# Loads of 1280, 1024 and 512 words, with the first 655 KB block issued ahead of the small ones, in a graph layer with layer norm

## The chip, the cores and the metric

The kernel runs on 8 NeuronCores of one Trainium2 chip, in two dies of four cores. Each core computes 1250 of the 10000 output rows on its own, and no core talks to another. The metric is device time in microseconds (us) of the slowest core. The engines of a core are TensorE (PE in the profile, PEld for its weight loads), VectorE (DVE), ScalarE (ACT), GpSimd (POOL) and SyncE (SP), which issues nearly all transfers; 16 DMA engines of the core carry them out.

## What is computed

Cut to what matters:

```python
def reference(x, adj, item_feat, W_item, b_item, W_user, b_user):
    h = item_feat @ W_item.T + b_item          # (10000, 128)
    b = x @ W_user.T + b_user                  # (10000, 128)
    y = x + relu(adj @ h + b)                  # adj is (10000, 10000), fp32
    m = mean(y, axis=-1); v = mean((y - m) ** 2, axis=-1)
    return (y - m) / sqrt(v + 1e-5)
```

Nearly all the work is `adj @ h`. Each core reads its 1250 rows of `adj`, 50 MB, once, and all of `item_feat`, 5 MB.

## The kernel before

**Products.** The contraction runs over 10000 items: 78 blocks of 128 items and a rest of 16. The blocks are put in 21 groups (`GROUPS`): group 0 is the rest, group 1 has two blocks, groups 2 to 20 have four each. For each group PE first makes `h` (`h_of`, L396) from a piece of `items`, DVE adds the bias (`h_add`, L529), ACT rounds it to `h_hi` (L474), and DVE makes the remainder `h_lo` (L537). The adjacency is likewise split in two: ACT rounds `raw` to `adj_hi` (`split`, L485) and DVE makes `adj_lo` (`rest`, L545). PE then adds three products, `h_lo*adj_hi`, `h_hi*adj_hi` and `h_hi*adj_lo` (`sum_unit`, L417), into PSUM accumulators of 498, 496 and 256 output rows (`RANGES`). The third product alone needs `adj_lo`.

**Units.** ACT, DVE and PE work through 87 units in one fixed order. In the body (groups 0 to 16, units 0 to 62) a unit is one block with all 1250 rows: one cast of 1250 words, nine matmuls. In the tail (groups 17 to 20, units 63 to 86) a unit is two blocks with the rows of one range: units 63 to 70 are for range 0 (996 words), 71 to 78 for range 1 (992 words), 79 to 86 for range 2 (512 words), six matmuls each. So each range can be finished while the next one is summed: `residual` (DVE L553), `centre_rows` (PE L438), `spread` (ACT L491, L496) and `normalise` (DVE L561, L566) of a finished range are put between later units.

**Loads.** `raw` is a ring of 20000 words on each of 128 partitions, filled in laps: laps 0 to 3 hold the body and lap 4 the tail. It is loaded in chunks (`CHUNKS`, made by `cut` in `lay_out_chunks`), each a contiguous piece of DRAM with one row for each partition. A unit may start when every chunk that it touches has landed. A chunk of 2048 words is 1.05 MB, one of 1280 words 655 KB, one of 1024 words 524 KB, one of 512 words 262 KB. There are 53 chunks. SP issues chunks, pieces of `items` (L326) and the block `user_side` (L351) in one stream, ordered by the loop over chunks at L344. Chunk c is held back (L334) until DVE is done with the units that lay in its place, and with the first unit of chunk c - 16, since 16 semaphores are used in turn (`LOADS`). A piece of `items` goes out when a chunk of its group is out, and from the fourth on when PE has used the piece that lay in its slot.

Of the kernel before, what the change touches and what calls it, by code (L numbers as in the profile page):

```python
# [28 lines left out]
P = 128  # L29
# [24 lines left out]
LINE = 64  # L54
LAP_BLOCKS = 16
LAP = LAP_BLOCKS * ROWS
PIECE = 2048

BODY_UNIT = 1
TAIL_UNIT = 2  # L60
# [40 lines left out]
def cut(at, end, sizes):  # L101

    cuts = []
    while at < end:
        size = min(sizes[min(len(cuts), len(sizes) - 1)], end - at)
        if end - at - size < PIECE // 4:
            size = min(end - at, PIECE + PIECE // 4) if len(cuts) >= len(sizes) - 1 else size
        cuts.append((at, size))
        at += size
    return cuts  # L110


def lay_out_chunks():

    chunks, dram = [], 0

    def add(lap, at, words, parts):
        nonlocal dram
        pitch = -(-words // LINE) * LINE
        chunks.append(Chunk(lap, at, words, parts, pitch, dram))  # L120
        dram += parts * pitch

    add(0, UNITS[0].at, ROWS, REST)
    for lap in range(LAPS):
        end = max(u.at + u.words for u in UNITS[1:] if u.lap == lap)
        if lap == 0:
            cuts = cut(0, end, [1280, 1280, PIECE])
        elif lap < TAIL_LAP:
            cuts = cut(0, end, [PIECE])
        else:  # L130
            cuts, at = [], 0
            for s, (_, rows) in enumerate(RANGES):
                n = rows * TAIL_GROUPS * GROUP_BLOCKS
                last = s == len(RANGES) - 1
                cuts += cut(at, at + n, [1024, 1024, 1024, 512, 512] if last else [PIECE])
                at += n
        for at, words in cuts:
            add(lap, at, words, P)
    return chunks, dram


CHUNKS, ADJ_WORDS = lay_out_chunks()


# [54 lines left out]
def stage_of_piece(i):  # L199

    return next(c for c, gs in enumerate(H_IN) if ITEM_PIECES[i][0] in gs)
# [11 lines left out]
def group_words(g):  # L213

    _, blocks, parts = GROUPS[g]
    return blocks * parts
# [21 lines left out]
def build(nc, adj_t, item_t, item_consts, user_consts, out):  # L238
    ctx = ExitStack()
    with ctx:  # L240
# [76 lines left out]
        def _(sp):  # L317
            def load_items(i):

                if i >= ITEM_SLOTS:  # L320
                    first, n = ITEM_PIECES[i - ITEM_SLOTS]
                    sp.wait_ge(h_product, first + n)
                first, n = ITEM_PIECES[i]
                words = sum(group_words(g) for g in range(first, first + n))
                at = P * sum(group_words(g) for g in range(first))
                sp.dma_start(items[:, i % ITEM_SLOTS, 0:words],  # L326
                             item_t[at:at + P * words].rearrange("(p w) -> p w", p=P)
                             ).then_inc(item_loaded[i % ITEM_SLOTS], 16)
# [9 lines left out]
                sp.dma_start(raw[0:chunk.parts, chunk.at:chunk.at + chunk.words], src[:, 0:chunk.words]  # L338
                             ).then_inc(raw_loaded[c % LOADS], 16)

            sp.dma_start(item_side[:, :], item_consts).then_inc(item_side_loaded, 16)  # L341
            load_items(0)
            loaded = 1
            for c in range(len(CHUNKS)):  # L344


                while loaded < len(ITEM_PIECES) and c and stage_of_piece(loaded) <= GROUP_OF_CHUNK[c - 1]:
                    load_items(loaded)
                    loaded += 1
                if GROUP_OF_CHUNK[c] == X_GROUP and GROUP_OF_CHUNK[c - 1] < X_GROUP:  # L350
                    sp.dma_start(user_side[:, :], user_consts).then_inc(user_side_loaded, 16)  # L351
                load_chunk(c)
# [112 lines left out]
        def _(act):  # L465
# [32 lines left out]
                last.then_inc(std_ready, 1)  # L498


            act.wait_ge(eps_ready, 1)
            nc.scalar.activation(std[:, 0, 0:1], eps_col[:, 0:1], ACT.Sqrt)
            for g in range(H_FIRST):
# [143 lines left out]
```

## Time and profile before

| | us |
|---|---|
| median of 3 runs | 185.9 (185.21 to 186.14) |
| the profiled execution, its own time | 186.13 |
| its span, slowest core (core 3) | 184.6 |
| spans of all cores | 183.0 to 184.6 |
| PE, PEld, DVE, ACT busy | 172.8, 144.5, 141.3, 111.2 |
| moved by DMA | 56.74 MB, mean 307 GB/s |

The span runs from the first to the last instruction of a core; the execution's own time is 1.5 us longer. A unit of the profile's matmul rows is one matmul, and their ends are modelled, so that a busy PE may in part be one that waits for the next operand. All rows below are of core 3.

### The profile page before, as it was taken

To read this page: it belongs to the slowest core of one execution; us is meant where nothing else is said; L and a number is where in the kernel's file an instruction comes from. 1 tells how busy PE (TensorE), PEld (TensorE's weight loads), DVE (VectorE), ACT (ScalarE), POOL (GpSimd) and SP (SyncE) were. 2 spreads that over 40 slices of the span, in tenths; PEclk is the share of its full clock that TensorE was granted. 3 is DMA by queue.
4 is the path that set the end of the run, shared out by engine and by line. 5 is a ranking of instruction groups with operands and counts; after the bars stand their busy time and mean duration, and the time that the engine had idled before them with its cause. 6 is when DMAs were issued, how large, how long until landed. Compare 5 with 4: busy or idle time off the path is not lost.

```text
span 184.6 us, 2383 instructions; the slowest of 8 cores (183.0 to 184.6 us)
## 1 busy us (share of the span) xinstructions
PE 172.8 (94%) x900; PEld 144.5 (78%) x900; DVE 141.3 (77%) x145; ACT 111.2 (60%) x135; POOL 1.1 (1%) x8
## 2 busy tenths in 40 slices
PE   5899999986999999999999999997999999999981
PEld 1688878864878888888888788885888887688980
DVE  0478497946749779797789788885989986899861
ACT  3363474528566766567284846645775766698821
POOL 2000000000000000000000000000000000000000
PEclk9999999998799999999999999999999999999999
DMA  5999999999999999999999999999999999999210
GB/s 93 284 308 334 328 353 339 342 334 356 329 336 341 341 354 325 338 312 311 359 328 314 336 347 357 343 332 350 339 339 340 321 342 341 336 334 313 81 55 28
DMA packets 10866, 56.74 MB, mean 307 GB/s; under 512 B 1142, under 2 KB 2648, under 8 KB 5736
## 3 DMA queue, kind: packets, MB, share of 16 engines
q1 hardware_dynamic: 10856, 56.60, 92.0%
q8 instruction: 7, 0.11, 0.3%
q14 instruction: 3, 0.02, 0.1%
HBM read 55.96 MB, written 0.64 MB: 307 GB/s over the span
## 4 chain that ended last, share of the span: by engine, by line
PE 46%; DMA 45%; ACT 3%; DVE 3%; SPq 1%; issue 1%
DMA raw<-adj_t 43%; PE acc L417 39%; PE ps_h L396 5%; DMA items<-item_t 3%; ACT adj_hi L485 2%; DVE adj_lo L545 2%; PE ps_y L438 1%; PE acc L429 1%; SPq L326 0%; DVE h_sum L529 0%; ACT squares L491 0%; DVE y L553 0%; DVE o L566 0%; SPq L338 0%; SPq L341 0%
## 5 line engine op out<-in xcount | busy, mean ns | idle before, releaser
L545 DVE TENSOR_TENSOR adj_lo<-raw,adj_hi 128x1250 fp32r<-128x1250 f32 (+4 forms) x87 | 113.1, 1335 | 16.4 <-ACT adj_hi L485 16.1
L485 ACT CAST adj_hi<-raw 128x1250 fp32r<-128x1250 f32 (+4 forms) x87 | 96.0, 1139 | 48.5 <-DMA raw<-adj_t 48.3
L417 PE MATMUL acc<-adj_hi,h_lo 128*128 128x496 f32 (+3 forms) x237 | 63.2, 370 | 3.4 <-ACT adj_hi L485 3.2
L417 PE MATMUL acc<-adj_lo,h_hi 128*128 128x496 f32 (+3 forms) x237 | 62.1, 366 | 0.2
L417 PE MATMUL acc<-adj_hi,h_hi 128*128 128x496 f32 (+3 forms) x237 | 60.8, 360 | 0.0
L417 PEld LDWEIGHTS acc<-adj_hi,h_lo 128*128 128x128 f32 (+1 forms) x237 | 40.7, 195 | 10.8 <-issue 5.6
L417 PEld LDWEIGHTS acc<-adj_lo,h_hi 128*128 128x128 f32 (+1 forms) x237 | 40.6, 195 | 9.5 <-DVE adj_lo L545 3.8
L417 PEld LDWEIGHTS acc<-adj_hi,h_hi 128*128 128x128 f32 (+1 forms) x237 | 40.9, 194 | 6.2
L529 DVE TENSOR_TENSOR h_sum<-ps_h,item_side 128x512 f32<-128x512 f32 (+2 forms) x21 | 13.8, 656 | 16.7 <-PE ps_h L396 16.7
L396 PE MATMUL ps_h<-item_side,items 128*128 128x128 f32 (+1 forms) x158 | 23.7, 299 | 2.1 <-DMA items<-item_t 2.1
L396 PEld LDWEIGHTS ps_h<-item_side,items 128*128 128x128 f32 (+1 forms) x158 | 21.2, 207 | 5.2 <-issue 2.9
L474 ACT CAST h_hi<-h_sum 128x512 fp32r<-128x512 f32 (+2 forms) x21 | 12.4, 591 | 16.5 <-DVE h_sum L529 16.5
L537 DVE TENSOR_TENSOR h_lo<-h_sum,h_hi 128x512 fp32r<-128x512 f32 (+2 forms) x21 | 13.7, 654 | 2.9 <-ACT h_hi L474 2.9
L491 ACT ACTIVATE squares<-ps_y 128x128 f32<-128x128 f32 (+2 forms) x10 | 2.6, 276 | 4.5 <-PE ps_y L438 4.5
L438 PE MATMUL ps_y<-centre,y 128*128 128x128 f32 (+2 forms) x20 | 2.9, 281 | 0.7 <-DVE y L553 0.7
L445 PE MATMUL ps_y<-warm 128*128 128x512 bf16 x5 | 2.3, 629 | 1.2 <-DVE warm L569 1.2
L438 PEld LDWEIGHTS ps_y<-centre,y 128*128 128x128 f32 (+2 forms) x20 | 2.4, 188 | 1.3 <-issue 1.3
L553 DVE SCALAR_TENSOR_TENSOR y<-acc,user_side 128x498 f32<-128x498 f32 (+2 forms) x3 | 1.9, 649 | 1.9 <-PE acc L417 1.9
L429 PE MATMUL acc<-user_side,w_user_res 128*128 128x498 f32 (+2 forms) x6 | 2.3, 512 | 0.0
L445 PEld LDWEIGHTS ps_y<-warm 128*128 128x128 bf16 x5 | 0.6, 135 | 2.0 <-DVE warm L569 1.2
L561 DVE RECIPROCAL rstd<-std 128x3 f32<-128x3 f32 (+3 forms) x5 | 0.6, 154 | 2.0 <-ACT std L496 2.0
L491 ACT ACTIVATION_READ_ACCUMULATOR squares<-ps_y 128x1 f32 (+2 forms) x10 | 2.0, 205 | 0.0
(16 smaller groups left out, 7.8 us busy)
## 6 DMA issues: line engine op xcount, KB each, us to landing
raw<-adj_t SPq DMA_DIRECT2D x39, 1024.0 KB, 25.9
items<-item_t SPq DMA_DIRECT2D x8, 512.0 KB, 24.7
raw<-adj_t SPq DMA_DIRECT2D x2, 784.0 KB, 27.8
raw<-adj_t SPq DMA_DIRECT2D x3, 512.0 KB, 23.9
raw<-adj_t SPq DMA_DIRECT2D x2, 640.0 KB, 7.5
raw<-adj_t SPq DMA_DIRECT2D x1, 1183.0 KB, 28.5
raw<-adj_t SPq DMA_DIRECT2D x1, 927.0 KB, 29.0
raw<-adj_t SPq DMA_DIRECT2D x1, 912.0 KB, 23.9
```

The source lines that it names most:

```text
L396: last = nc.tensor.matmul(ps_h[g % 2][0:parts, b, :], items[:, i % ITEM_SLOTS, at:at + parts], w_item_t, start=True, stop=True)
L417: last = nc.tensor.matmul(acc[s][:, 0:rows], weights[0:unit.parts, h_slot, unit.b0 + b, :], moving[0:unit.parts, at:at + rows], start=not ...
L429: nc.tensor.matmul(acc[s][:, 0:rows], w_user_res[:, :], x_t[:, first:first + rows], start=False, stop=False)
L438: last = nc.tensor.matmul(ps_y[s][0:n, q // P, :], y[:, at:at + n], centre[:, :], start=True, stop=True)
L445: nc.tensor.matmul(ps_y[0][:, :, :], warm[:, 0:P], warm[:, :], start=True, stop=True)
L474: nc.scalar.copy(h_hi[0:parts, g % H_SLOTS, 0:blocks, :], h_sum[0:parts, g % H_SUM_SLOTS, 0:blocks, :]).then_inc(h_hi_ready, 1)
L485: nc.scalar.copy(split_of(adj_hi, u), raw_of(UNITS[u])).then_inc(hi_ready, 1)
L491: last = nc.scalar.activation(squares[0:n, q // P, :], ps_y[s][0:n, q // P, :], ACT.Square, accum_out=sum_sq[0:n, s, q // P:q // P + 1])
L529: nc.vector.tensor_tensor(h_sum[0:parts, g % H_SUM_SLOTS, 0:blocks, :], ps_h[g % 2][0:parts, 0:blocks, :], bias, ALU.add).then_inc(h_sum_r ...
L537: nc.vector.tensor_tensor(h_lo[0:parts, g % H_SLOTS, 0:blocks, :], h_sum[0:parts, g % H_SUM_SLOTS, 0:blocks, :], h_hi[0:parts, g % H_SLOTS ...
L545: nc.vector.tensor_tensor(split_of(adj_lo, u), raw_of(UNITS[u]), split_of(adj_hi, u).bitcast(FP32), ALU.subtract).then_inc(lo_ready, 1)
L553: nc.vector.scalar_tensor_tensor(out=y[:, first:first + rows], in0=acc[s][:, 0:rows], scalar=b_user_col, in1=x_t[:, first:first + rows], o ...
```

## The change

Three edits. `PIECE` becomes 1280 words and is used from the first chunk on in laps 0 to 3, where before only the two first chunks had 1280 words. In lap 4 the chunks of ranges 0 and 1 have 1024 words in place of 2048, and those of range 2 have 512 in place of 1024, 1024, 1024, 512, 512. There are now 87 chunks in place of 53: 63 in place of 40 for the body and 24 in place of 13 for the tail. The bytes and their order are the same. Last, the start: SP issues the first 655 KB chunk (chunk 1), then the 16-row chunk 0, and `item_side` (131 KB) and the first piece of `items` (139 KB) are issued by ACT ahead of its first instruction.

```diff
-PIECE = 2048
+PIECE = 1280
+TAIL_PIECE = 1024
...
         if lap == 0:
-            cuts = cut(0, end, [1280, 1280, PIECE])
+            cuts = cut(0, end, [PIECE])
...
-                cuts += cut(at, at + n, [1024, 1024, 1024, 512, 512] if last else [PIECE])
+                cuts += cut(at, at + n, [TAIL_PIECE // 2 if last else TAIL_PIECE])
...
-            sp.dma_start(item_side[:, :], item_consts).then_inc(item_side_loaded, 16)
-            load_items(0)
-            loaded = 1
-            for c in range(len(CHUNKS)):
+            load_chunk(1)
+            load_chunk(0)
+            load_items(1)
+            loaded = 2
+            for c in range(2, len(CHUNKS)):
...
-                while loaded < len(ITEM_PIECES) and c and stage_of_piece(loaded) <= GROUP_OF_CHUNK[c - 1]:
+                while loaded < len(ITEM_PIECES) and stage_of_piece(loaded) <= GROUP_OF_CHUNK[c - 1]:
...
+            act.dma_start(item_side[:, :], item_consts).then_inc(item_side_loaded, 16)
+            words = sum(group_words(g) for g in range(ITEM_PIECES[0][1]))
+            act.dma_start(items[:, 0, 0:words], item_t[0:P * words].rearrange("(p w) -> p w", p=P)
+                          ).then_inc(item_loaded[0], 16)
             act.wait_ge(eps_ready, 1)
```

On SP at the start of the program, `raw` is the adjacency and `items` the item features. Before:

```order
L341 DMA item_side<-item_consts 128x256
L326 DMA items<-item_t 128x272
L338 DMA raw<-adj_t 16x1250
L326 DMA items<-item_t 128x512
L338 DMA raw<-adj_t 128x1280
L326 DMA items<-item_t 128x512
L338 DMA raw<-adj_t 128x1280
L338 DMA raw<-adj_t 128x2048
```

And now, on SP at the same place:

```order
L340 DMA raw<-adj_t 128x1280
L340 DMA raw<-adj_t 16x1250
L328 DMA items<-item_t 128x512 x2
L340 DMA raw<-adj_t 128x1280 x2
L328 DMA items<-item_t 128x1024
L340 DMA raw<-adj_t 128x1280 x4
```

The large chunk moved from fifth place to first, and the two small loads left SP. They stand on ACT now, at the start of its program:

```order
L505 DMA item_side<-item_consts 128x256
L507 DMA items<-item_t 128x272
L510 ACT_TABLE_LOAD
L510 ACTIVATE std<-eps_col 128x1
L478 CAST h_hi<-h_sum 16x128
```

They moved ahead of the table load, and nothing else changed its place on ACT. On SP at the end of the loads, the tail's chunks before:

```order
L338 DMA raw<-adj_t 128x2366
L338 DMA raw<-adj_t 128x2048 x3
L338 DMA raw<-adj_t 128x1824
L338 DMA raw<-adj_t 128x2048 x3
L338 DMA raw<-adj_t 128x1792
L338 DMA raw<-adj_t 128x1024 x3
L338 DMA raw<-adj_t 128x512 x2
```

And now, in the same place:

```order
L340 DMA raw<-adj_t 128x830
L340 DMA raw<-adj_t 128x1024 x7
L340 DMA raw<-adj_t 128x800
L340 DMA raw<-adj_t 128x1024 x7
L340 DMA raw<-adj_t 128x768
L340 DMA raw<-adj_t 128x512 x8
```

Each tail unit of ranges 0 and 1 now has nearly a chunk of its own, where two units shared one. The work of PE, DVE and ACT on the units is the same, instruction for instruction.

## Rows read from the trace of the kernel before

**Rows 1.** Page: the chain that ended last, shares by engine and by line.
```profile
PE 46%; DMA 45%; ACT 3%; DVE 3%; SPq 1%; issue 1%
DMA raw<-adj_t 43%; PE acc L417 39%; PE ps_h L396 5%; DMA items<-item_t 3%; ACT adj_hi L485 2%; DVE adj_lo L545 2%; PE ps_y L438 1%; PE acc L429 1%; SPq L326 0%; DVE h_sum L529 0%; ACT squares L491 0%; DVE y L553 0%; DVE o L566 0%; SPq L338 0%; SPq L341 0%
```

**Rows 2.** Waits: engine, line and what it waited for: us, times, longest.
```profile
ACT adj_hi L485 <- DMA raw<-adj_t: 48.3, 36, 3.6
```

**Rows 3.** Windows: engines' busy us (instructions), TensorE clock, DMA share, GB/s.
```profile
1.85:3.00 1.15, 1.15 (x4) 0.30 (x2) 0.00 (x0) 0.37 (x2) 0.00 (x0) 1.00 1.48 283
3.00:4.25 1.25, 0.51 (x2) 0.00 (x0) 0.00 (x0) 0.00 (x0) 0.00 (x0) 1.00 0.35 33
4.25:5.00 0.75, 0.33 (x2) 0.14 (x2) 0.00 (x0) 0.00 (x0) 0.00 (x0) 1.00 0.77 179
5.00:8.00 3.00, 2.44 (x11) 1.97 (x10) 1.41 (x4) 1.40 (x3) 0.00 (x0) 1.00 0.95 276
20.00:160.00 140.00, 135.97 (x724) 114.58 (x723) 113.24 (x103) 88.07 (x86) 0.00 (x0) 0.99 1.00 338
```

**Rows 4.** Windows of four stretches whose loads differ in size.
```profile
26.00:38.00 12.00, 11.81 (x67) 9.80 (x65) 9.83 (x10) 6.81 (x7) 0.00 (x0) 1.00 0.99 341
40.00:52.00 12.00, 9.98 (x39) 7.40 (x39) 6.70 (x7) 8.04 (x8) 0.00 (x0) 0.86 0.99 340
72.00:80.00 8.00, 8.00 (x48) 7.05 (x47) 7.01 (x7) 4.63 (x5) 0.00 (x0) 1.00 0.97 324
160.00:170.00 10.00, 9.98 (x48) 7.96 (x48) 9.79 (x13) 8.40 (x18) 0.00 (x0) 1.00 0.98 319
```

**Rows 5.** Page: issues of the large chunks, KB each, us to landing.
```profile
raw<-adj_t SPq DMA_DIRECT2D x39, 1024.0 KB, 25.9
```

**Rows 6.** Timeline of SP: start, duration, the first loads issued.
```profile
0.74 0.39 SPq L341 DMA_DIRECT2D item_side<-item_consts  x1
2.58 0.43 SPq L338 DMA_DIRECT2D raw<-adj_t  x1
```

**Rows 7.** Timeline of ACT, start of the program.
```profile
0.74 1.28 ACT L502 ACT_TABLE_LOAD   x1 [0.74 <-PEq L640]
5.68 0.30 ACT L474 CAST h_hi<-h_sum 16x128 fp32r<-16x128 f32 x1 [3.44 <-DVE h_sum L529]
...
26.60 1.24 ACT L485 CAST adj_hi<-raw 128x1250 fp32r<-128x1250 f32 x1 [1.02 <-DMA raw<-adj_t]
```

**Rows 8.** Chain in order of time: one body group on PE.
```profile
53.47 6.86 PE acc L417 x36
60.33 0.89 PE ps_h L396 x8
```

**Rows 9.** Timeline of PE: unit 52, and unit 71 of the tail.
```profile
127.40 0.82 PE L417 MATMUL acc<-adj_hi,h_lo 128*128 128x498 f32 x3 [1.24 <-ACT adj_hi L485]
...
161.25 0.71 PE L417 MATMUL acc<-adj_lo,h_hi 128*128 128x496 f32 x2
```

**Rows 10.** Timelines of ACT and DVE in the tail.
```profile
156.02 1.95 ACT L485 CAST adj_hi<-raw 128x996 fp32r<-128x996 f32 x2 [1.19 <-DMA raw<-adj_t]
158.94 1.95 ACT L485 CAST adj_hi<-raw 128x992 fp32r<-128x992 f32 x2 [0.97 <-DMA raw<-adj_t]
160.00 1.19 DVE L545 TENSOR_TENSOR adj_lo<-raw,adj_hi 128x992 fp32r<-128x992 f32 x1 [0.61 <-ACT adj_hi L485]
169.74 4.66 ACT L485 CAST adj_hi<-raw 128x512 fp32r<-128x512 f32 x8 [0.32 <-DMA raw<-adj_t]
```

**Rows 11.** Chain in order of time: PE from unit 71's end to its last sum.
```profile
161.98 1.12 PE ps_y L438 x8
163.11 10.87 PE acc L417 x54
173.97 0.89 PE ps_y L438 x8
174.86 4.28 PE acc L417 x36
```

## The prediction

> **What bounds the kernel now.** I read the chain of waits first. It splits the span between PE, 46%, and DMA, 45%, and of the DMA share nearly all is the adjacency [rows 1]. Two engines with half each mean that one waits for the other in turn, so the next question is which has slack. The waits answer it: the cast of ACT, first of the three steps of each unit, waited 48.3 us for chunks, 36 times [rows 2]. The windows agree: from 20 to 160 us the DMA engines are busy all the time, at 338 GB/s [rows 3]. PE is faster than that: a group of four blocks takes it 6.86 + 0.89 = 7.75 us [rows 8], while the group's data, 4 x 640 KB of adjacency and 262 KB of items, 2.82 MB in all, takes 2.82 / 0.338 = 8.35 us. So the stream of loads sets the pace, and PE can catch up 0.6 us in each group. PE's busy share of 94% hides that, because its rows stretch over waits.
>
> The end is different. The last casts, eight of 512 words, run from 169.74 to 174.4 [rows 10], and the PE is the only engine on the chain from 161.98 on: 1.12 + 10.87 + 0.89 + 4.28 = 17.2 us up to 179.14, without a wait [rows 11]. In this stretch the data is there and PE has a backlog. So the time is: the moment at which unit 71 is through PE (161.96), which the stream sets, plus 17.2 us of PE, plus what follows the last sum, 5.5 us to the end of the span. A change can help by an earlier or faster stream, or by a shorter way from a word's place in the stream to PE before unit 71. It can harm by a slower stream.
>
> **The change part by part.**
>
> *The start.* Before, SP spends 0.39 to 0.43 us on each issue and gets to the first large load at 2.58 [rows 6]. From 1.85 to 3.00 the engines move small rows at 283 GB/s; then nearly nothing moves until 4.25 (33 GB/s), and 179 and 276 GB/s follow [rows 3]. Against 338 GB/s the loss up to 8 us is 0.06 + 0.38 + 0.12 + 0.19 = 0.75 MB, 2.2 us of stream. How much of it comes back depends on the hole from 3.0 to 4.25. It is not a lack of work alone, for SP issued three more small loads between the two rows. The first bytes move 1.1 us after the first issue, at 1.85, so the first chunk of the adjacency, third in SP's order and issued about 1.7, begins near 2.8: the hole begins with it. If the hole goes with that first touch of the adjacency, it now comes about 1.1 us earlier, in place of the 0.33 MB that the small rows moved ahead of it, and the gain is near nothing: 1.1 - 0.33 / 0.338 = 0.1 us, plus up to half of the loss behind it (0.15 of 0.31 MB, 0.4 us). If it was lack of queued bytes, all but the loss of 5 to 8 us returns: 0.56 / 0.338 = 1.7 us. I take 0.5, near the first end, since loads were queued when the hole began; bounds 0 and 1.7.
>
> The issue on ACT costs two times some 0.42 us [rows 6] ahead of the table load, which then ends near 2.9 instead of 2.0. ACT's next work waits until 5.68 for DVE [rows 7], so this is hidden with 2.6 us to spare. `item_side` now shares the engines with a 655 KB chunk and may land 1 to 2 us later, which delays the first products of PE by as much. That is covered too: by 26.60 ACT waits for data again [rows 7], and 2 us more would be caught up in four groups, at 0.6 us each. Nobody needs it before the tail.
> The Trainium skill, page "DMA: Bandwidth & Descriptors", section "Issuing engines are not separate DMA queues", says that issuing from two engines only saves sequencer time, since the same 16 engines do the work. By that rule what is done on ACT could give no more than the two issues taken off SP, 0.8 us; no row shows it yet, and the sum above does without it.
>
> *The number of loads.* There are 34 more chunks, 23 in the body and 11 in the tail, and their rows shrink from 8192 bytes to 5120, 4096 and 2048. No row prices that directly, so I bound it by stretches. Below nothing or nothing: from 26 to 38 us the stream holds two loads of items (4096-byte rows) and `user_side` (5516-byte rows) among large chunks and moves 341 GB/s, against 340 from 40 to 52 with large chunks alone [rows 4]. The other end: 72 to 80, with a chunk of 1568 words and a load of items, moves 324, and 160 to 170, with chunks of 1792 and 1024 words, moves 319 [rows 4]. At 319 in place of 338 all the rest of the stream (some 52 MB behind the start) would need 9 us more. These stretches are mixtures and the neighbours differ too, so the high end is far out. With a queue that is never empty (25.9 us from issue to landing [rows 5]) a fixed cost for each load is mostly hidden behind the other loads. I take 0.9 us for 34 loads, 26 ns each, near the end that the pair 26 to 38 and 40 to 52 gives, because that is the pair with the most small loads; the range must reach towards the other end.
> The Trainium skill, page "DMA: Bandwidth & Descriptors", section "Bandwidth", speaks against this edit: it advises loads of 1 MiB or more, and its section "Anatomy of one DMA" gives, for loads issued by GpSimd, 2.0 us plus bytes / 436 GB/s. As an estimate by that page a chunk of 1.05 MB takes 4.4 us alone; the windows' 338 GB/s put chunks 3.1 us apart. So the fixed part overlaps here, and the rule's loss is not simply added.
>
> *Waits of SP.* With 16 semaphores, chunk c waits for the first unit of chunk c - 16, now a smaller distance in bytes. The tightest place is the end: the last chunk waits for the remainder of unit 70 instead of unit 56. DVE makes that remainder ahead of unit 71's, so before 160.00 [rows 10]; the stream has then still some 14 chunks to bring ahead of the last one, over 5 MB or 15 us. Cost nothing; if cover failed, the last 262 KB chunks would come late one for one.
>
> *Smaller chunks and the way to PE.* A unit starts when its last chunk has landed, and a chunk of 2048 words lands as a whole 2048 x 512 bytes / 338 = 3.1 us after its first word. In the body the units are mostly finished by data earlier now, which removes idle time such as the 1.24 us before unit 52 [rows 9]: that chunk ended 1942 words behind the unit, now 150 words. PE gets to the tail about 1.2 us earlier (147.3 instead of 148.5). In the tail each chunk of 2048 words held two units: both were ready together, at 156.02 and at 158.94 [rows 10]. Now the first of each pair is ready when half of the chunk is there, 1.55 us earlier. Unit 71: landed 158.92 before, 157.4 now. Then the cast 1.0 (half of 1.95) and the remainder 1.2 [rows 10], and the last two matmuls 0.7 [rows 9], so PE ends it at 157.4 + 2.9 = 160.3 instead of 161.96, 1.7 earlier. PE is free for it: unit 70, whose chunk lands at 156.0 as before, is done by 158.9. From there PE has 17.2 us of work [rows 11] and data ahead of it (the slack of the stream there is small but positive, 1.5 us of stream against 1.36 of PE for a unit), so the gain stays. From it 0.2 goes where layer norm work of range 0 now meets the casts of unit 75. I take 1.5; bounds 0 (the stream is what PE follows at every later unit too) and 1.7.
>
> Sum: -0.5 (start) + 0.9 (more loads) - 1.5 (tail) = -1.1 us. On the profiled execution, 186.13, that gives 185.0. This execution stands 0.2 above the median of 185.9, so the forecast is **184.8**. With the bounds that are likely in this case it goes from 183.4 to 185.8.
>
> **The rivals.**
>
> *Slower: short rows cost bandwidth.* Every chunk of the body now has 5120-byte rows. If each carries a fixed cost on its DMA engine that the shared memory doesn't hide, the stream slows. For it: 319 and 324 GB/s where chunks had odd sizes; against: 341 from 26 to 38 [rows 4]. The 50 MB that change size, at 338, take 148 us; 3% on that is 4.4 us, less 2.0 for start and tail: 186.1 + 2.4 = 188.5, 188.3 by the median, with 186.9 to 190 around it. It decides from a loss of 1.4% of bandwidth on, for that eats the 2.0. This is also where the rule of 1 MiB points (the Trainium skill, page "DMA: Bandwidth & Descriptors", section "Bandwidth").
>
> *Faster: the hole at the start closes.* Then the start gives 1.7 instead of 0.5, and the sum is -2.3: 183.6, down to 182.7 if the loads cost nothing. For it: the large load was issued only at 2.58; against: loads were queued when the hole began.
>
> *The tail's gain doesn't come.* If PE stays as far behind (backlog from the body, or other cores finish last), the sum is -0.5 + 0.9: 186.3, no change. For it: PE's row of work without a wait begins at 127.4, ahead of the tail. Against: 1.24 us of idle time just before that goes.
>
> **How the numbers follow.** Forecast 0.45, slower rival 0.30, start rival 0.13, no tail gain 0.12. About 0.5%, 0.93 us, is what a measurement of this kernel can tell from no change, so faster means under 185.0 and slower over 186.8. The forecast's case lies a little over half under 185.0 (0.25) and the rest within; the start rival is all faster (0.13); the tail rival is mostly within (0.09, and 0.03 slower); the slower rival is nearly all over 186.8 (0.28). Faster 0.38, same 0.29, slower 0.33. Cases of both signs carry weight: the likeliest one's own range is 183.4 to 185.8; the range for 8 in 10 leaves out the far ends of the two outer cases: 183.0 to 189.0.
>
> **What would show it.** Windows of 20 to 160 us: 336 GB/s or more bears out the forecast, under 333 the slower rival. The hole under 100 GB/s near 2 to 3.3 us instead of 3 to 4.25 shows that it goes with the first touch; none at all, the start rival. The cast of unit 71 should start near 157 and PE's last sum end near 178, with casts in the tail that wait for each chunk singly. The last cast should still end 4 to 5 us before PE's last sum; if both ends moved alike, the tail gave nothing. The forecast is wrong if the stream's rate changes by more than 1%, in either direction.

## The result, and the profile after

The changed kernel takes **188.03 us** (median; 187.33 to 189.59), the kernel before, measured beside it, 186.02 us (185.21 to 186.37). The ratio is 1.0121, 95% interval [1.0083, 1.0159]: slower by 1.2%, where I had forecast 184.8 us, 0.6% faster. The number lies in my range (183.0 to 189.0) and almost on my slower rival (188.3). Measured again later it was 188.20 against 186.21, 1.0105 [1.0064, 1.0146]. Medians here and below are over all executions of a kernel, ratios over those in which no die's cores were slowed together.

The profiled execution of after took 189.59 us, its longest span is that of core 0. The page of it, in parts: the engines' packets (what one DMA engine moves at a time; here a packet is a row of a load), the chain by engine, and the issues.

```profile
span 187.8 us, 2450 instructions; the slowest of 8 cores (183.2 to 187.8 us)
...
DMA packets 15763, 56.75 MB, mean 302 GB/s; under 512 B 1686, under 2 KB 3192, under 8 KB 15752
...
DMA 63%; PE 21%; DVE 8%; ACT 5%; issue 1%; ACTq 0%
...
raw<-adj_t SPq DMA_DIRECT2D x58, 640.0 KB, 22.6
raw<-adj_t SPq DMA_DIRECT2D x14, 512.0 KB, 19.4
```

PE had 46% of the chain and DMA 45% [rows 1]; now DMA has 63% and PE 21%. The chain's last stay at a load, from the lists of the two chains in order of time, before and after:

```profile
97.76 28.24 DMA raw<-adj_t
```

```profile
140.74 19.76 DMA raw<-adj_t
```

It ended at 126.00 us before and ends at 160.50 now. The packet line of the kernel before, to be held against the one above:

```profile
DMA packets 10866, 56.74 MB, mean 307 GB/s; under 512 B 1142, under 2 KB 2648, under 8 KB 5736
```

This line holds the cause, as the experiments will show: same bytes, far more packets.

The windows of core 0 of after (us; PE, PEld, DVE, ACT, POOL busy; clock; DMA share; GB/s), to be held against [rows 3]:

```profile
1.85:3.00 1.15, 1.15 (x4) 0.30 (x2) 0.00 (x0) 1.14 (x2) 0.00 (x1) 1.00 0.48 142
3.00:4.25 1.25, 0.51 (x2) 0.00 (x0) 0.00 (x0) 0.16 (x1) 0.00 (x0) 1.00 1.01 392
4.25:5.00 0.75, 0.00 (x0) 0.00 (x0) 0.00 (x0) 0.00 (x0) 0.00 (x0) 1.00 0.89 281
5.00:6.00 1.00, 0.00 (x0) 0.00 (x0) 0.00 (x0) 0.00 (x0) 0.00 (x0) 1.00 0.95 197
6.00:8.00 2.00, 1.01 (x4) 0.63 (x5) 0.28 (x1) 0.00 (x0) 0.00 (x0) 1.00 1.04 292
10.00:13.00 3.00, 2.52 (x9) 1.91 (x8) 2.13 (x3) 0.88 (x2) 0.00 (x0) 1.00 0.97 294
20.00:160.00 140.00, 136.33 (x723) 112.65 (x722) 113.17 (x102) 87.79 (x83) 0.00 (x0) 1.00 1.00 335
```

The hole at 3.00 to 4.25 (33 GB/s before) is gone. In its place core 0 moves 25 and 119 GB/s in the two quarters of a microsecond from 2.00 to 2.50; a shallower hole (197) stands at 5 to 6, and a new shallow one at 10 to 13. Over 20 to 160 us the rate is 335 GB/s on this core, and the mean over the eight cores fell from 337.8 to 333.6 (that of the second trace of after; the eight cores of a trace agree within 2). From 20 to 160 us the engines were never idle in either kernel: their share is 1.00.

The waits of core 0 of after, ACT's for chunks first, and ACT's timeline in the tail:

```profile
ACT adj_hi L489 <- DMA raw<-adj_t: 46.3, 51, 2.7
...
PEld ps_h L400 <- DMA item_side<-item_consts: 4.4, 1, 4.4
```

```profile
158.44 1.03 ACT L489 CAST adj_hi<-raw 128x996 fp32r<-128x996 f32 x1 [0.25 <-DMA raw<-adj_t]
160.52 1.02 ACT L489 CAST adj_hi<-raw 128x996 fp32r<-128x996 f32 x1 [1.05 <-DMA raw<-adj_t]
161.85 1.02 ACT L489 CAST adj_hi<-raw 128x992 fp32r<-128x992 f32 x1 [0.30 <-DMA raw<-adj_t]
...
168.95 8.74 ACT L489 CAST adj_hi<-raw 128x992 fp32r<-128x992 f32 x12
```

Before, the cast waited 36 times [rows 2] and the casts of the tail came in pairs [rows 10]; now it waits 51 times and the casts of the tail wait for each chunk singly, as the chunks of two units were made chunks of one. But the cast of unit 71, that at 161.85, starts 2.9 us later than before (158.94 [rows 10]) on the slowest core, and not 1.5 us earlier. The end of the chain of after (start, us):

```profile
171.24 6.18 PE acc L421 x32
177.43 0.89 PE ps_y L442 x8
178.31 4.27 PE acc L421 x36
```

The last casts end at 168.95 + 8.74 = 177.7 and PE's last sum at 182.6, 4.9 us apart; before it was 4.7 (174.4 and 179.1, [rows 10, 11]). The whole tail has moved to the right by 3.4 us on the slowest core, and by 1.5 us in the mean of the cores (PE's last sum ends at 178.4 before, at 179.9 after).

### The profile page after: what moved, and what is told of

It reads as the page before. It is cut to its first block, busy times and chain, and to the rows that moved or that the text cites. A ratio compares the mean times of both kernels' runs of the same rounds, so it can differ in the third digit from the quotient of the medians.

```text
span 187.8 us, 2450 instructions; the slowest of 8 cores (183.2 to 187.8 us)
## 1 busy us (share of the span) xinstructions
PE 174.2 (93%) x900; PEld 142.5 (76%) x900; DVE 142.8 (76%) x145; ACT 113.5 (60%) x135; POOL 1.1 (1%) x8
## 4 chain that ended last, share of the span: by engine, by line
DMA 63%; PE 21%; DVE 8%; ACT 5%; issue 1%; ACTq 0%
DMA raw<-adj_t 60%; PE acc L421 16%; DVE adj_lo L553 6%; ACT adj_hi L489 3%; DMA items<-item_t 3%; PE ps_h L400 3%; DVE h_sum L537 2%; PE ps_y L442 1%; ACT h_hi L478 1%; ACT squares L495 0%; DVE h_lo L545 0%; DVE y L561 0%; DVE o L574 0%; ACTq L505 0%; ACT std L500 0%
## 5 line engine op out<-in xcount | busy, mean ns | idle before, releaser
L553 DVE TENSOR_TENSOR adj_lo<-raw,adj_hi 128x1250 fp32r<-128x1250 f32 (+4 forms) x87 | 114.8, 1337 | 22.0 <-ACT adj_hi L489 21.2
L489 ACT CAST adj_hi<-raw 128x1250 fp32r<-128x1250 f32 (+4 forms) x87 | 98.2, 1141 | 48.7 <-DMA raw<-adj_t 46.3
L421 PEld LDWEIGHTS acc<-adj_hi,h_lo 128*128 128x128 f32 (+1 forms) x237 | 40.1, 193 | 12.4 <-issue 6.8
L421 PEld LDWEIGHTS acc<-adj_lo,h_hi 128*128 128x128 f32 (+1 forms) x237 | 39.6, 191 | 12.3 <-DVE adj_lo L553 6.8
L400 PE MATMUL ps_h<-item_side,items 128*128 128x128 f32 (+1 forms) x158 | 23.2, 297 | 3.6 <-DMA items<-item_t 3.5
```

Source lines behind the costliest of these rows:

```text
L400: last = nc.tensor.matmul(ps_h[g % 2][0:parts, b, :], items[:, i % ITEM_SLOTS, at:at + parts], w_item_t, start=True, stop=True)
L421: last = nc.tensor.matmul(acc[s][:, 0:rows], weights[0:unit.parts, h_slot, unit.b0 + b, :], moving[0:unit.parts, at:at + rows], start=not ...
L489: nc.scalar.copy(split_of(adj_hi, u), raw_of(UNITS[u])).then_inc(hi_ready, 1)
L553: nc.vector.tensor_tensor(split_of(adj_lo, u), raw_of(UNITS[u]), split_of(adj_hi, u).bitcast(FP32), ALU.subtract).then_inc(lo_ready, 1)
```

## The experiments

Beside the medians I use the mean of the eight cores' spans over all runs of a kernel ("mean span" below), since the slowest core alone is a noisy number. It is 183.5 to 183.6 us for the kernel before in all sets of runs but the last, where it is 184.7; for after it is 184.8. Its standard error is 0.04 to 0.2 us for the kernels whose mean span is given. The code cuts are shortened: `[...]` stands for what is left out, and a remark names the run where one cut shows several.

**1. The parts alone.** Start: only the new order of the first loads. Chunks: only the new sizes; body: only 1280 in the body; tail: only 1024 and 512 in the tail.

```diff
-PIECE = 2048
+PIECE = 1280                  # chunks, body
+TAIL_PIECE = 1024             # chunks, tail (cut of the last lap alone)
```

> The start of the change alone: the 655 KB chunk first, two small loads on ScalarE's queue; chunks as before (53 of them). If the changed start is what costs (first products 3 us later on PE, two queues that share the engines), this is slower than before by 1 us or more and the 16 DMA engines drift apart as in the changed kernel. If the number of loads is what costs, this is within 0.5 us of before, at best 0.5 us faster, since the stream is 0.4 us earlier at 14 us in the changed kernel.

> The chunks of the change alone (87 of 1280, 1024 and 512 words), start as before. If the number or shape of the loads costs, this shows the whole loss or more: 2 to 2.5 us over before, last landing some 2.5 us later. If the start costs, it is no slower than before and up to 1 us faster, since the tail follows the stream more closely.

> Only the body's chunks go to 1280 words (63 for 40); tail and start as before. The theory that body loads slow the stream and let single DMA engines fall behind expects the last landing 1.5 to 3 us later and the time 2 to 3.5 us over before, more than with the finer tail, which gives about 1 us back. The theory that the finer tail costs (262 KB loads) expects no change.

> Only the tail's chunks become finer (24 for 13); body and start as before. The theory of the body's loads expects the tail's gain alone: last landing within 0.5 us of before, PE's last sum about 1 us earlier, time 0.5 to 1.2 us under before. The theory that small loads of the tail cost expects 1 us or more over before.

| kernel | us | ratio to before, 95% | mean span | SP's loads of chunks |
|---|---|---|---|---|
| before | 186.04 | | 183.5 | 53 |
| start | 185.82 | 0.9984 [0.9958, 1.0009] | 182.9 | 53 |
| chunks | 187.94 | 1.0096 [1.0061, 1.0132] | 184.8 | 87 |
| body | 188.10 | 1.0126 [1.0091, 1.0161] | 185.5 | 76 |
| tail | 185.66 | 0.9983 [0.9957, 1.0008] | 182.9 | 64 |

The body's 1280-word chunks alone hold the whole loss, +1.9 us of mean span. Start and tail are each -0.7. Body and tail add up (1.9 - 0.7 = 1.2; chunks alone 1.3). The start does not: chunks alone have a mean span of 184.8, and with the start added, the changed kernel, it is 184.8 again. The traces show it in the stream: the last chunk lands at 173.1 us before and 171.7 with the start alone, at 175.4 with the chunks alone and 175.6 in after (means of the cores).

**2. Why the body costs.** Four versions of it. A pitch (the distance from the start of a row to that of the next) of 8192 bytes for the 1280-word rows in DRAM; chunks of 1024; 2048-word chunks carried by two loads of half the columns each (4096-byte rows at a pitch of 8192); and the 1280-word body with 8 semaphores in place of 16, so that SP waits for a free one and not in the issue.

```diff
+        if parts == P and words <= 2048 and lap < TAIL_LAP:
+            pitch = 2048                                      # pitch 8K
-PIECE = 1280
+PIECE = 1024                                                  # body 1024
-sp.dma_start(raw[...at : at + words], src[:, 0:words])
+for a, n in pieces_of(c):                                     # halves of columns
+    sp.dma_start(raw[...at + a : at + a + n], src[:, a:a + n])
-LOADS = 16
+LOADS = 8                                                     # 8 semaphores
```

> The body in chunks of 1280 words (as in the run with the body alone, 1.26% over before), but each DRAM row starts on a multiple of 8192 bytes, as rows of 2048 words did. If the loss comes from where the 5120-byte rows start in memory, it goes: 0 to 0.4% over before. If it comes from the number of loads or the bytes of a row, it stays: 1.0 to 1.5% over.

> The body in chunks of 1024 words (78 for 40 of before, 63 with 1280), tail and start as before. If the cost grows with the number of loads or of rows, it is (78 - 40) / (63 - 40) = 1.65 times that of 1280-word chunks: about 2.1% over before. If odd row lengths were the cause (5120 bytes against 4096 and 8192), this is no slower than before, within 0.4%.

> Chunks as before, but each large body chunk is carried by two loads of half its columns, on the same semaphore, so that units become ready just as coarsely. If the number of loads by itself costs, this is 1.5 to 2.2% over before, like chunks of 1024 words. If the finer gating of SP and of the units (each chunk waiting on its own unit) is what costs, this is within 0.4% of before.

> Body chunks of 1280 words again, but 8 semaphores in place of 16: SP may have at most 8 chunks out and so waits on a semaphore and is no longer held in the issue itself (135 us in all at 1280 words, 38 to 43 before). If being held in the issue is what slows the stream or lets single DMA engines fall behind, most of the 1.26% goes. If it is only a sign of a full queue, the time stays 1.0 to 1.6% over before, or more if 5.2 MB in flight are too few.

Beside 186.45 us of before: pitch 8K 202.98, 1.0895 [1.0853, 1.0936]; body 1024 188.45, 1.0111 [1.0077, 1.0145], mean span 186.1; halves of columns 196.91, 1.0581 [1.0534, 1.0628]; 8 semaphores 188.30, 1.0106 [1.0071, 1.0142]. The last clears one suspect: with short chunks SP is held in its issues much longer (138 us in all in the body alone, before 42; means of the cores); with 8 semaphores it is 36 us, and the time is still that of the body alone. The windows 20 to 160 of the slowest cores of body 1024 and of pitch 8K:

```profile
20.00:160.00 140.00, 133.62 (x711) 110.80 (x710) 111.92 (x100) 86.36 (x83) 0.00 (x0) 1.00 1.00 332
```

```profile
20.00:160.00 140.00, 127.03 (x655) 101.29 (x654) 102.24 (x92) 79.24 (x74) 0.00 (x0) 1.00 0.98 318
```

Body 1024 slows the stream as expected in kind (332 GB/s), and by less than the size I wrote (1.1% and not 2.1%). Pitch and column halves came out far above anything that I had written for them. Gaps between rows in DRAM are another and far larger loss: the same loads, the same rows and bytes as the body alone (335 GB/s), only 3072 bytes skipped after each row, 318 GB/s on the slowest core and 14.9 us more. Short rows are not the same thing as broken-up memory, so neither column halves nor pitch say anything on the change, whose chunks lie without gaps in DRAM.

**3. Row or load.** Short chunks have both more loads and more rows. These two part them. Two blocks: one load of 1 MB as before, but stored and read as two blocks of 128 rows of 4096 bytes. Even and odd: rows of 8192 bytes as before, but two loads of 64 rows each, for the even and for the odd partitions.

```diff
-sp.dma_start(raw[0:parts, at:at + words], src[:, 0:words])
+src = adj_t[...].rearrange("(b p w) -> p b w", b=2, p=P)      # two blocks
+sp.dma_start(dst.rearrange("p (b w) -> p b w", b=2), src)
+for b in range(2):                                            # even and odd
+    sp.dma_start(dst[b:P:2, :], src[64 * b:64 * (b + 1), 0:n])
```

> The kernel before, but each body chunk of 2048 words is stored in DRAM as two blocks of 128 rows of 1024 words, and one load brings both: as many loads as before (1 MB each, unbroken), twice the rows, each of 4096 bytes. Theory of the row (each row's packet has a fixed cost, some 9 ns): as slow as the body of 1024-word chunks, 1.011, the stream at 331 GB/s. Rival, theory of the load (each DMA costs, whatever its rows): as fast as before, 1.000, 337 GB/s.

> The kernel before, each body chunk carried by two loads of 64 rows of 8192 bytes: the first for the even partitions, the second for the odd ones, each unbroken in DRAM. Theory (the 35% loss of the loads of the first and the last 64 partitions came from the range of partitions that was written at one time): with partitions from the whole range the loss goes, and the time is that of the theory of the row, 1.000, or of the load, 1.010. Rival (64 rows in a load, 4 for each of 16 engines, are themselves slow): as slow as before the change of partitions, 1.3.

Beside 186.28 us: two blocks **188.74**, 1.0148 [1.0113, 1.0184], mean span 186.1; even and odd **186.68**, 1.0017 [0.9991, 1.0043], mean span 184.0 (before: 183.6). The packet lines of the pages, two blocks first, then even and odd:

```profile
DMA packets 15090, 56.74 MB, mean 304 GB/s; under 512 B 1142, under 2 KB 2648, under 8 KB 14184
```

```profile
DMA packets 11491, 56.75 MB, mean 307 GB/s; under 512 B 1766, under 2 KB 3272, under 8 KB 6360
```

The kernel before has 10866 packets on its page, in the repeat below too. Two blocks: 4224 more, which is 33 chunks x 128 rows. Even and odd: 625 more, 16 for each of 39 loads, and one. So a load adds 16 small packets, and 39 loads cost at most 0.35 us of mean span; a row adds one packet, and that is what costs. Two blocks has the loads and the waits of before, so it also clears the finer waits of SP and ACT that short chunks bring. Per DMA engine two blocks have 33 x 128 / 16 = 264 rows more and 2.5 us more of mean span: **9.3 ns a row**. The body of 1280 has 23 x 8 = 184 more and costs 1.9 us, 10 ns a row; the body of 1024 38 x 8 = 304 and 2.5 us, 8 ns. The packet records of the traces agree: the median packet of 8192 bytes takes 309 ns, that of 4096 bytes 159, so 150 ns are for 4096 bytes and 9 for the packet. The means, which hold the times of contention too, are 382 ns (repeat of before) and 197 (two blocks): two short ones take 11 ns more than a long one. After has 4897 packets more than before: 34 loads x (128 + 16), and one.

Two blocks tells one thing more: SP is held in its issues for 133 us there, with the 53 loads of before. Where an issue holds SP for more than 1.5 us, 1.2 to 1.4 thousand rows are on their way in the mean in before, body alone, after and two blocks, in 9 to 10 loads in the first three and in fewer than 7 in two blocks. So what fills up goes by rows more than by loads.

The first try at halves had been the first and the last 64 partitions:

```diff
+for a, b in ((0, 64), (64, 128)):
+    sp.dma_start(raw[a:b, ...], src[a:b, 0:chunk.words])
```

> The kernel before with each chunk of the body carried by two loads, one of its first 64 partitions and one of its last 64: rows stay 8192 bytes and every load is one unbroken stretch of memory, but there are some 38 loads more, each half as large. Theory (the cost lies in the rows, a fixed part for each): as many rows as before, so no loss, 186.0 us, ratio 1.000 +- 0.003. Rival (the cost lies in the load, whatever its rows): 38 loads at 48 to 53 ns are 1.8 to 2.0 us more, 187.9 us, ratio 1.010, like the 1280-word body. Below or above both, something else counts: how the 64 rows are dealt to the 16 engines.

It took 252.12 us, 1.3484 [1.3429, 1.3538]. The slowest core's window:

```profile
20.00:160.00 140.00, 105.14 (x490) 85.04 (x488) 75.97 (x68) 56.88 (x55) 0.00 (x0) 0.90 1.02 228
```

The same number of loads, rows, bytes and packets (11491) as even and odd, whose rate is 338: only the range of partitions that is written at one time differs. The DMA share is 1.02 at 228 GB/s: the engines are busy, but their packets take longer (8192 bytes in 575 ns on average, in even and odd 382). The Trainium skill, page "DMA: Bandwidth & Descriptors", section "The descriptor swizzle", has, in a load of 128 partitions, 0 to 63 written through one half of the 16 ports and 64 to 127 through the other. That would fit. As an estimate by that page, half of the 435 GB/s that it gives for all ports would be 218; the eight cores move 228 to 239, and in that lie the loads of items, which span all partitions. No run here shows the ports themselves.

**4. The parts together, and longer chunks.** Start and tail with the 2048-word body; the same with 3072 words; after once more; before once more, in the place of an experiment.

> The kernel before with two of the three parts of the change: the loads at the start reordered, and the tail cut into chunks of 1024 and 512 words; the body keeps its chunks of 2048. Theory (the loss of the change lies in the body's 1280-word chunks alone, and the other two parts are independent): the ratios of the two parts alone, 0.9984 and 0.9983, multiply to 0.997, 185.4 us beside 186.0, at the edge of what can be told. Rival (the parts get in each other's way: work moved earlier at the start meets the same late engines at the end): no better than either alone, 0.998 to 1.003.

> The run of start and tail together with body chunks of 3072 words (1.57 MB, rows of 12288 bytes) in place of 2048. Theory (each row that a load carries has a fixed cost of some 9 ns beside 0.0367 ns a byte, so long rows make the stream faster): the body's 34 or so loads become 25, and at the 48 ns a load that the body of 1280 cost, the stream gains 0.4 to 0.5 us; 184.9 us, 0.994 to 0.998 of the kernel before. Rival (what matters is when a chunk is whole: a longer chunk lands later for its first unit and its buffer comes free later): the rate stays at 338 GB/s or falls, waits of ScalarE get longer, and the time is 186.5 to 188.

> The changed kernel once more, as it stands, beside the three above on one chip. If the start's part is worth as much in company as alone, it stands at 1.008 (1.0096 of the chunks alone times 0.9984 of the start alone). If the start's gain is lost in company, or is turned into a loss, it stands at 1.010 to 1.013 as in the first measurement (1.0121).

> The kernel before, unchanged, run in the place of an experiment. In every experiment so far the measured time stands 1.77 us over the longest core's span, in the runs of the kernel before 1.55 us. Theory (the 0.22 us come from the place in the measurement and not from any change): this run shows 1.77 us too, and a median 0.2 us above the kernel before, ratio 1.001; then the start alone and the tail alone gained 0.4 to 0.6 us each, not 0.2 to 0.4. Rival: it shows 1.55 us and ratio 1.000, and each edited kernel pays 0.22 us outside its spans.

Start and tail: **185.34 us, 0.9954 [0.9931, 0.9977]**, mean span 182.3: faster than both kernels, and the two gains add up (-0.7 and -0.7 alone, -1.3 together). Body of 3072: 190.23, 1.0182 [1.0138, 1.0225]. After: 188.20, 1.0105 [1.0064, 1.0146]. Before as its own run: 185.91, 1.0003 [0.9979, 1.0027].

The miss is the 3072-word body. Its stream is no slower (338 GB/s), but the gain that the theory asks for does not show: 11 loads fewer than start and tail are 88 rows fewer on each engine, 0.8 us by the figure above, and the last chunk lands at 172.9 us, in start and tail at 172.6. The mean packet of 12288 bytes takes 578 ns, 385 for 8192 bytes, where a packet of 8192 takes 382. So the price of a row is shown up to 8192 bytes, and that longer rows gain more is not. PE is what fails: waits of PE, and windows of core 7.

```profile
PE ps_h L397 <- DMA items<-item_t: 11.3, 4, 5.0
```

```profile
110.00:120.00 10.00, 10.00 (x60) 8.90 (x59) 8.43 (x8) 5.27 (x5) 0.00 (x0) 1.00 1.02 339
120.00:130.00 10.00, 7.03 (x37) 6.06 (x35) 5.21 (x5) 6.01 (x6) 0.00 (x0) 0.87 0.99 342
130.00:140.00 10.00, 10.00 (x48) 8.69 (x47) 6.87 (x7) 5.75 (x6) 0.00 (x0) 0.79 1.00 333
```

The pieces of items are issued between chunks, so with 3072-word chunks they land later for PE, which waits for them for up to 5 us at a time. After such a wait (7.03 us busy of 10) the granted clock is 0.87 and then 0.79 of 2.4 GHz, stretches that mix its two levels, 1.2 and 2.4 GHz. PE falls behind by more than it can catch up (0.6 us a group) and ends 7 to 10 us after the last chunk has landed, in start and tail 4. Of the body sizes tried, 1024, 1280, 2048 and 3072, 2048 is the best: shorter rows cost stream, and longer chunks, in this order of issue, delay the items.

The repeat of before was for another term. Each execution is longer than its longest span: by 1.55 us for before, by 1.76 to 1.81 for after and for every experiment up to here. The repeat of before stands at 1.54, and so do the two blocks; even and odd at 1.81. So 0.22 us outside the spans belong to most of the edited kernels, not to the measurement. Their origin stays open.

**5. Where the start's gain goes.** First, the loads that were moved to ScalarE's queue are issued by SP behind the 655 KB block:

```diff
             load_chunk(1)
+            sp.dma_start(item_side[:, :], item_consts).then_inc(item_side_loaded, 16)
+            load_items(0)
             load_chunk(0)
...
-            act.dma_start(item_side[:, :], item_consts).then_inc(item_side_loaded, 16)
-            act.dma_start(items[:, 0, 0:words], item_t[...]).then_inc(item_loaded[0], 16)
```

> The changed kernel with the item constants and the first piece of items issued by SyncE behind the 655 KB block, before the 80 KB block, and none by ScalarE. With chunks of 1280 the engines of the changed kernel are already 1.8 us apart at 40 us (last minus mean of a load), in the kernel with the 1280-word body alone 1.15 us. Theory (two queues at the start leave the engines apart, and that eats the start's gain): the spread at 40 us falls to some 1.2 us, and the time by 0.6 us, to 187.5 us, 1.007. Rival (the early short chunks do it, whichever queue): no change, 1.010.

It took 187.42 us, 1.0074 [1.0047, 1.0102]. The median is what the theory said, but its two reasons did not show: the mean span, 184.7, is that of after (184.8), so the start's gain did not come back, and the spread (the slowest DMA engine's end of a load behind the mean of the 16) was 1.5 us for the loads that land near 40 us, between the 1.7 and 1.4 of two traces of after. What fell is the distance of the slowest core from the mean (1.1 us, after 1.7 and 1.9), and the intervals overlap. I call it inconclusive. For the mean, one queue or two made no difference. The Trainium skill, page "DMA: Bandwidth & Descriptors", section "Issuing engines are not separate DMA queues", says that loads run on the same 16 DMA engines whichever engine issued them. The mean spans agree.

SP's timeline gave the next suspect. After, core 0:

```profile
2.58 1.24 SPq L340 DMA_DIRECT2D raw<-adj_t  x2
8.76 0.33 SPq L328 DMA_DIRECT2D items<-item_t  x1
9.13 2.32 SPq L340 DMA_DIRECT2D raw<-adj_t  x4
```

The start alone, core 5:

```profile
2.57 1.28 SPq L338 DMA_DIRECT2D raw<-adj_t  x2
10.20 0.33 SPq L326 DMA_DIRECT2D items<-item_t  x1
10.57 1.86 SPq L338 DMA_DIRECT2D raw<-adj_t  x3
```

Both stand for 5 to 6 us at a piece of items that needs a slot freed by PE's first product, which comes later since the items do; in before this issue is at 5.9 (mean of the cores). In the start alone the last load ahead of the wait is one of 1 MB, in after of 655 KB, so after could run out of queued bytes near 10 us. To test it, items later: each piece issued two chunks later in after, as the cut shows; one chunk later (`c - 2`) in start and tail.

```diff
-while loaded < len(ITEM_PIECES) and stage_of_piece(loaded) <= GROUP_OF_CHUNK[c - 1]:
+while loaded < len(ITEM_PIECES) and stage_of_piece(loaded) <= GROUP_OF_CHUNK[max(c - 3, 0)]:
```

> The changed kernel, each piece of items issued two chunks later than there; so the piece for which SyncE waits on TensorE's first product (it stands from 3.9 us to 8.8 to 10.4 us in the changed kernel, to 5.7 us in the kernel before) has two more 655 KB chunks issued ahead of it. Theory (the start's gain is lost beside the 1280-word chunks because what is issued ahead of that wait, 2.8 MB, is used up at about 10 us, and the next load lands some 2 us after the wait ends): the dip at 10 to 13 us goes, the whole stream lands 0.3 to 0.5 us earlier, and the time is 187.4 to 187.8 us, ratio 1.007 to 1.009. Rival (TensorE has its items later and falls behind, or the dip moves only): no gain, 1.0105 to 1.012.

> The start and the tail of the change with the body of 2048 words (0.9954 of the kernel before in its first run), and each piece of items issued one chunk later, so that 1 MB more is issued ahead of SyncE's first wait. Theory: the small dip at 13 to 14 us (254 GB/s in one core's windows) goes, 0.2 us at most; 185.1 us, ratio 0.994. Rival: no difference from 0.9954, or 0.5 us slower through items that come late for TensorE's sums of every later stage.

Beside 187.48 us of before on that chip: 190.34, 1.0143 [1.0088, 1.0199], and 188.73, 1.0078 [1.0041, 1.0115]. Without the edit they stood, in other sets, at 1.0105 [1.0064, 1.0146] and 0.9954 [0.9931, 0.9977]: the second is clearly slower with it, and for the first the intervals overlap, so that no gain is all that can be said. PE's waits of the first, and then of the second:

```profile
PE ps_h L400 <- DMA items<-item_t: 13.3, 8, 4.6
```

```profile
PE ps_h L397 <- DMA items<-item_t: 11.2, 6, 5.1
```

This is the rival that I had written down, and the finding of the 3072-word body again: items that are issued later starve PE (start and tail without the edit: 5.5 us, once, at the start). The dip was still there in the first (281 to 292 GB/s from 11 to 14 us, on core 0), so the theory of the bytes ahead of the wait is not borne out; since PE's waits cost time in the same runs, they do not refute it either. Where the start's 0.7 us go beside 1280-word chunks stays open.

## Why the prediction was wrong, point by point

**The bound** was read rightly: the stream sets the pace of the body, PE the last 17 us.

**The step that failed is "The number of loads": "+0.9 us for 34 loads, 26 ns each".** It priced loads; the price belongs to rows. 34 loads have 34 x 8 = 272 rows more on each DMA engine, and at 9.3 ns that is 2.5 us, 74 ns a load. The rows of the profile that I took for its near end, 341 GB/s in 26 to 38 and 340 in 40 to 52 [rows 4], could not carry it: the three short-row loads in the first window have, by their sizes, some 11 rows more on each engine than the same bytes in 8192-byte rows, 0.1 us of 12 us, 1%, which is 3 GB/s and less than such windows differ by among themselves (319 to 341 in [rows 4]). I also argued that a fixed cost is "mostly hidden behind the other loads" by a queue that is never empty. That holds for what a load costs (even and odd: 39 loads more, +0.35 us of mean span) and is false for what a row costs: it is busy time of the very engines whose share is 1.00. The last chunk lands 2.5 us later in after (175.6 us, before 173.1; means of the cores).

**The slower rival** named this mechanism, a fixed cost of each short row on its engine, and the place, the body. Its 3% of bandwidth was too much (338 to 334 GB/s, 1.2%), and the 188.3 us it gave came out by luck: too large a loss was set off by a start's gain that did not come and by the last two terms below, which it did not have. It decides "from a loss of 1.4%", I wrote; a loss of 1.2% was enough, since 0.5 us of the 2.0 us set against it did not come.

**The start, -0.5:** alone -0.7 of mean span, as sized. In company with the 1280-word body, nothing. The hole at 3.00 went when the first chunks moved ahead, and a short one stands at 2.00 to 2.50: neither of my two marks (the same hole earlier, or none) fits, and no run here isolates what makes it. The cover for ACT's two issues held. PE's first product came at 8.0 us where it came at 4.1 (means of the cores), 3.9 us later and not "1 to 2 us"; the start alone gained all the same.

**The tail, -1.5:** tail alone shows -0.7, and its 88 additional rows on each engine cost 0.8 by the figure above; so the way to PE is shorter by 1.5 us, as predicted. From the landing of the last chunk to the end of PE's last sum it is 5.4 us before and 5.3 in its repeat (means of the cores), 3.9 in the tail alone, 4.3 and 4.4 in after and its repeat, which bears this out.

**Not in the sum at all:** 0.22 us outside the spans; and the slowest core. The last load's slowest DMA engine is 1.9 us behind the mean of the 16 in before, 3.0 in after and 2.8 in its repeat, and the slowest core is 1.7 and 1.9 us above the mean of the cores, before 1.0 to 1.3.

Term by term: -1.1 as forecast, +1.6 (rows: 2.5 in place of 0.9), +0.5 (start), +0.2 (outside the span), +0.4 to 0.9 (slowest core) makes +1.6 to +2.1 us, and +2.0 was measured. The rows' price is shown by experiment, the loss of the start's gain is shown but not explained, and the slowest core's share is only seen.

Of the marks I had set, the rate of 20 to 160 us was 335 on the slowest core and 333.6 in the mean of the repeat's cores, between "336 or more" and "under 333": both thresholds assumed that a loss of 1% is small. At a stream that is busy for 170 us it is 1.7 us, twice what a measurement can tell. The single waits of the tail came, and the last cast still ends 4.9 us before PE's last sum; the cast of unit 71 near 157 and the last sum near 178 did not come (161.85 and 182.6 on the slowest core). The chances that I wrote beside the cases add up to 0.31 for the same time and 0.31 for slower, where my totals say 0.29 and 0.33.

The rule of 1 MiB (the Trainium skill, page "DMA: Bandwidth & Descriptors", section "Bandwidth") pointed the right way, and the runs say what it stands for here. Loads of 512 KB with 8192-byte rows lost nothing that the ratio can tell (1.0017), and loads of 1 MB with 4096-byte rows lost 1.5%. Here the length of the row decided, and not the size of the load.

## What to carry to other kernels

In a kernel whose 16 DMA engines are busy throughout, price a load by the packets that it puts on an engine, bytes plus some 9 ns a row, and not by the number of loads: here that price was not hidden behind anything, since the engines were the bound. Cut short chunks only where the wait for a whole chunk is on the path that sets the end, as in this tail, and keep long rows, without gaps in DRAM and over the whole range of partitions, everywhere else, as long as the small loads that are issued between them still come in time. A term of 1% of the stream needs its own measurement; windows of a few us that mix loads can't bound it.

## What the runs showed of the hardware that I had not expected

- Loads confined to partitions 0 to 63 or 64 to 127 in turn run the stream at 228 GB/s, loads of the same size on even or odd partitions at 338 (slowest cores): 252.1 against 186.7 us.
- Rows of 5120 bytes with 3072 bytes skipped behind each in DRAM: 203.0 us, without the gaps 188.1. The engines also drift apart: the last load's slowest engine is 7.8 us behind the mean of the 16, without gaps 2.2.
- A load costs its engines 16 small packets, under 10 ns of mean span each load (0.35 us for 39), while each row of 4096 or 5120 bytes costs 8 to 10 ns on its engine beside its bytes. Rows of 12288 bytes gained nothing over 8192.
- SP was held in its issues with some 1.2 to 1.4 thousand rows on their way, in 9 to 10 loads of 128 rows or in fewer than 7 when most had 256. Being held cost nothing by itself.
- The time outside the longest core's span was 1.54 to 1.56 us in before, its repeat and two blocks, and 1.76 to 1.81 in all other kernels, the start alone with its 53 loads included.
